# An adaLN transformer block with a mixture of experts on one core: the first batch normalized during the setup, other batch ends, zero rows from DRAM, slot numbers loaded ahead of the transposes

## The chip, the core and the metric

The kernel runs on one core of one Trainium2 chip. The metric is the device time of one execution in microseconds (us). Five engines matter: TensorE (PE, with its weight loads as PEld), VectorE (DVE), ScalarE (ACT), GpSimd (POOL) and SyncE (SP), which only issues DMAs here.

## The reference

Four batches of 512 tokens of width 512 go through attention with low-rank queries and keys, and then through 16 routed experts (four for each token) beside a shared one. Cut to what matters:

```python
mod = (silu(c) @ wmod).reshape(4, 6, 1, 512)
sa, ca, ga, sb, cb, gb = (mod[:, i] for i in range(6))   # ga, gb: kept away from zero
h = layernorm(x) * (1 + ca) + sa
q_latent, kv_latent = h @ wq_down, h @ wkv_down          # 192 and 128 wide
q = [q_latent @ wq_up, rope(q_latent @ wq_rope)]         # 16 heads, 128 + 64
k = [kv_latent @ wk_up, rope(h @ wk_rope)];  v = kv_latent @ wv_up
x = x + ga * (softmax(causal(q @ k.T * scale)) @ v) @ wo
h = layernorm(x) * (1 + cb) + sb
top_vals, top_idx = top_k(softmax(h @ router_w.T), 4)    # renormalized
routed = sum over the four: weight * (silu(h @ w_gate[e]) * (h @ w_up[e])) @ w_down[e]
shared = (silu(h @ sh_gate) * (h @ sh_up)) @ sh_down
x = x + gb * (routed + sigmoid(h @ sh_gate_w) * shared)
```

## The kernel before

Every f32 product is three matmuls of a high and a low part (`three`, L64 to L68), so one product of 512 columns is a triple L66, L67, L68. The program has four parts that follow one another, with a barrier between them.

**Setup** (`setup_block`, 0 to some 99 us). The weights come in, and for each head the up and down projections are multiplied with one another; DVE copies a head's transposes (`head_T`, L355) and splits products, ACT takes high parts, POOL splits the rope weights (L186 to L191), and SP stores each finished head into scratch in DRAM (`scratch_head_w`).

**Attention** (`attention_block`, some 99 to 1115 us). A loop over four batches, each with 16 heads in four groups of four. `steps` calls one function `step` on each engine; its argument j runs from 1 to 4 in a group, and PE makes the scores of head k while it transposes the probabilities of head k-1 (`turn_probs`) and multiplies them with the values (`context`). At j = 1 of a later group (`out`) the group before is projected by `wo` into the banks PT and CT (`project_out`) and gated and added to `xt` (`gate_tile`, `add_tile`). The last step of a batch (`tail`) ends the last head, projects the last group and makes the latents of the coming batch out of its normalized tokens `xn`: POOL normalizes them (`normalize_one`, L636), PE transposes them (`turn_x`, L908), DVE modulates them (`take_x`, L1119), and ACT and POOL or DVE split them (`h_high`, `h_low`). The first batch's `xn` is loaded and normalized at the start of this part. In the steps j = 1 to 4 after a batch's first head, the finished rows of the batch before, a tile at each step, are modulated on POOL (`modulate`, L650 and L652), transposed (`turn_rows`, L914, into the bank ROWS), copied by ACT (`rows_taken`, L784 and L786), and multiplied with the router (`router`, L920, into the bank LOGITS). The order on each engine is that of the code, and semaphores join the engines.

SP loads each head's products (`load_head`, into the two buffers of `head_w_in`) two heads ahead, and writes zero rows into the token scratch (`blank`, L567), a sixteenth of them behind each of the last four heads of a batch. All of these are on one DMA queue (q1), which is served in order:

```python
for h in range(9, NH):
    load_head(b, h)
    if h >= NH - 4:
        blank(b, h - (NH - 4))
```

**Shared expert and routing lists** (`shared_block`, to some 1500 us) are not touched.

**Routed experts** (`routed_block`, to some 2115 us). 79 slots of 128 tokens, one expert to a slot, two slots to a turn of a hardware loop (`slots`). PE's `body` makes for slot j: the up products (`up`, L66 to L68 from `wt_hi`), the transposes of the next slot's tokens (`turn`, L2119), the down products of slot j-1, and the transposes of the activation of slot j (`act`, L2153). `up` begins with two register loads, the number of weight pieces that it needs (`slot_needs`) and the buffer that they lie in (`slot_buf`).

## Time and profile before

| what | us |
| --- | --- |
| median of 3 runs (lowest and highest) | 2114.87 (2112.69 to 2118.03) |
| the profiled execution's own time | 2116.45 |
| its span in the trace | 2114.6 |
| PE busy | 1888.9 (89%) |
| DVE, ACT and POOL busy | 1090.1, 633.7 and 920.6 |

The profiled execution lies 1.6 us above the median, and 1.8 us of its time lie outside the span. Its mean granted TensorE clock is 0.952 of full speed. In the trace a time is counted from the span's start. A matmul's row overlaps the one after it, so the pace of PE is the difference of two starts, and "idle before" with a name is the time in which an engine stood until that name was ready.

### The profile page before, as it was taken

The page shows a single profiled execution, that of the slowest core. Times are in us where ns is not written, and L with a number is a line of the kernel's source. Part 1 is how long each engine was busy: PE and PEld are TensorE (multiplying, and loading weights), DVE is VectorE, ACT ScalarE, POOL GpSimd, SP SyncE. Part 2 cuts the span into 40 slices and gives each one's busy share as a digit, 9 for nine tenths or more (in the row PEclk, how much of TensorE's full clock was granted, in tenths as well). Part 3 has the DMA queues.
Part 4 walks back from the last instruction along what each step waited for, and adds up shares of the span by engine and source line. Part 5 has one row for each costly group of instructions (what it writes and reads, how often), then busy time and mean ns, then how long its engine had stood idle before and what let it go on. Part 6 is the DMA issues. An engine that isn't in the chain of part 4 may idle for free. (4 is left out here: it accounts for less than half of the span.)

```text
span 2114.6 us, 32327 instructions
## 1 busy us (share of the span) xinstructions
PE 1888.9 (89%) x9892; PEld 1613.1 (76%) x9893; DVE 1090.1 (52%) x2752; ACT 633.7 (30%) x1476; POOL 920.6 (44%) x883
## 2 busy tenths in 40 slices
PE   6769998999789998999977999999799999999991
PEld 4358876788678876788765788888698888988881
DVE  2547775777558766577654654444422222222224
ACT  0224443444325433344331111111222223222220
POOL 1333334643345335543331145532545455556644
PEclk9979998999899998999987999999999999999996
DMA  9621290327803295232917024421443444346977
GB/s 278 211 71 39 45 109 17 119 84 69 86 33 108 70 94 54 70 95 49 109 61 285 30 87 143 157 92 18 155 166 125 154 159 159 131 148 194 209 152 176
DMA packets 194845, 243.72 MB, mean 115 GB/s; under 512 B 105001, under 2 KB 123305, under 8 KB 192062
## 3 DMA queue, kind: packets, MB, share of 16 engines
q1 hardware_dynamic: 167176, 158.35, 34.0%
q0 software_dynamic: 18880, 74.72, 12.3%
q10 hardware_dynamic: 8698, 9.51, 1.5%
q8 instruction: 48, 0.79, 0.2%
q14 instruction: 43, 0.35, 0.1%
HBM read 155.61 MB, written 86.93 MB: 115 GB/s over the span
## 5 line engine op out<-in xcount | busy, mean ns | idle before, releaser
L66 PE MATMUL ps_routed<-wt_hi,h_tile_hi 128*128 x632 | 212.0, 335 | 22.1 <-issue 15.3
L68 PE MATMUL ps_routed<-wt_hi,h_tile_lo 128*128 x632 | 204.1, 323 | 0.0
L67 PE MATMUL ps_routed<-wt_lo,h_tile_hi 128*128 x632 | 204.0, 323 | 0.0
L677 POOL TENSOR_TENSOR qr_lo<-qr_full,qr_hi 128x512 fp32r<-128x512 f32 x64 | 83.2, 1300 | 262.5 <-DVE qr_hi L1176 262.5
L683 POOL TENSOR_TENSOR xt<-xt,gated 128x512 f32<-128x512 f32 x64 | 82.5, 1291 | 246.4 <-DVE gated L1324 246.4
L803 ACT ACTIVATE pt_hi<-ps_attn 128x128 fp32r<-128x128 f32 (+3 forms) x256 | 109.8, 438 | 262.2 <-PE ps_attn L985 261.8
L809 ACT ACTIVATE probs<-ps_attn,nmx 128x128 f32<-128x128 f32 (+3 forms) x256 | 134.9, 527 | 160.3 <-DVE nmx L1195 158.5
L2172 DVE SCALAR_TENSOR_TENSOR act<-ps_routed,slot_weight,silu 128x352 f32<-128x352 f32 x79 | 46.1, 584 | 243.3 <-PE ps_routed L68 225.5
L1192 DVE CUSTOM_DVE_ANT_0 ps_attn<-ps_attn,mask 128x128 f32<-128x128 f32 (+3 forms) x256 | 126.7, 495 | 66.9 <-PE ps_attn L68 63.0
L2043 POOL TENSOR_TENSOR wt_lo<-raw,wt_hi 128x704 fp32r<-128x704 f32 (+1 forms) x105 | 156.5, 1522 | 0.0
L2040 POOL CAST wt_hi<-raw 128x704 fp32r<-128x704 f32 (+1 forms) x105 | 69.2, 709 | 188.6 <-PE ps_routed L68 186.6
L66 PE MATMUL ps_shared<-h_hi,gu_hi 128*128 128x512 f32 x352 | 138.0, 392 | 14.3 <-POOL gu_lo L1553 14.3
L1165 DVE TENSOR_TENSOR pt_lo<-ps_attn,pt_hi 128x128 fp32r<-128x128 f32 (+3 forms) x256 | 122.8, 483 | 45.6 <-ACT pt_hi L803 44.9
L66 PEld LDWEIGHTS ps_routed<-wt_hi,h_tile_hi 128*128 128x128 f32 x632 | 119.1, 188 | 33.7 <-issue 32.5
L1204 DVE TENSOR_SCALAR probs<-probs,rsum 128x128 f32<-128x128 f32 (+3 forms) x256 | 137.7, 538 | 3.9
L67 PE MATMUL ps_shared<-h_lo,gu_hi 128*128 128x512 f32 x352 | 137.8, 392 | 0.0
L68 PE MATMUL ps_shared<-h_hi,gu_lo 128*128 128x512 f32 x352 | 137.7, 391 | 0.0
L2055 POOL DMA_INDIRECT acc<-scratch_xs,rank_slot x64 | 100.1, 1564 | 65.3 <-DMA scratch_xs<-y 34.8
L985 PE MATMUL ps_attn<-ident,probs 128*128 128x128 f32 x640 | 113.2, 282 | 16.2 <-DVE ctx_lo L1165 8.4
L67 PEld LDWEIGHTS ps_routed<-wt_lo,h_tile_hi 128*128 128x128 f32 x632 | 119.4, 189 | 0.0
L68 PEld LDWEIGHTS ps_routed<-wt_hi,h_tile_lo 128*128 128x128 f32 x632 | 119.2, 189 | 0.0
L2177 DVE TENSOR_TENSOR a_lo<-ps_routed,a_hi 128x384 fp32r<-128x384 f32 x79 | 44.1, 558 | 143.0 <-ACT a_hi L2098 141.2
(291 smaller groups left out, 5192.9 us busy)
## 6 DMA issues: line engine op xcount, KB each, us to landing
raw<-in_w_exp POOLq DMA_DIRECT2D x14, 2176.0 KB, 8.5
head_w_in<-scratch_head_w SPq DMA_DIRECT2D x64, 384.0 KB, 3.3
scratch_xs<-zeros SPq DMA_DIRECT2D x16, 1320.0 KB, 22.1
rows_in<-scratch_xs SPq DMA_DIRECT2D x80, 256.0 KB
scratch_xs<-y SPq DMA_DIRECT2D x79, 256.0 KB
wmod<-in_wmod ACTq DMA_DIRECT2D x6, 1024.0 KB, 8.6
scratch_head_w<-head_w SPq DMA_DIRECT2D x16, 384.0 KB, 2.9
raw<-in_w_sgu SPq DMA_DIRECT2D x5, 1024.0 KB
```

Of the source, the lines that this page charges most:

```text
L66: nc.tensor.matmul(out, w_hi, x_hi, start=start, stop=False)
L67: nc.tensor.matmul(out, w_hi, x_lo, start=False, stop=False)
L68: return nc.tensor.matmul(out, w_lo, x_hi, start=False, stop=stop)
L677: nc.gpsimd.tensor_tensor(qr_lo[:, par, :], qr_full[:, :], r32(qr_hi[:, par, :]), ALU.subtract).then_inc(qr_lo_ready, 1)
L803: nc.scalar.activation(pt_hi[:, 0:i + 1, i * P:(i + 1) * P], ps[:, TURN[i], 0:(i + 1) * P].rearrange("p (k q) -> p k q", q=P), ACT.Copy).t ...
L809: nc.scalar.activation(probs[:, par, i, 0:(i + 1) * P], ps[:, S0 + i, 0:(i + 1) * P], ACT.Exp, bias=nmx[:, par, i:i + 1], scale=SCALE, acc ...
L985: last = nc.tensor.transpose(ps[:, TURN[i], c * P:(c + 1) * P], probs[:, par, i, c * P:(c + 1) * P], t["ident"][:, :])
L1165: nc.vector.tensor_tensor(out, bank, r32(hi), ALU.subtract).then_inc(ready, 1)
L1192: nc.vector.tensor_tensor_reduce(scores, scores, t["mask"][:, (TT - 1 - i) * P:], 1.0, MASKED, ALU.add, ALU.max, mx[:, par, i:i + 1]).then ...
L1204: nc.vector.tensor_scalar(probs[:, par, i, 0:(i + 1) * P], probs[:, par, i, 0:(i + 1) * P], rsum[:, par, i:i + 1], None, ALU.mult).then_in ...
L2043: nc.gpsimd.tensor_tensor(wt_lo[:, buf, cols], raw[e % 2][:, cols], r32(wt_hi[:, buf, cols]), ALU.subtract).then_inc(w_lo_ready, 1)
L2055: nc.gpsimd.indirect_dma_start(acc[:, i, :], None, d["xs"], bass.IndirectOffsetOnAxis(ap=t["rank_slot"][:, i, rank:rank + 1], axis=0), com ...
```

## The change

Four pieces, each in its own place.

1. The first batch's `xn` is loaded in the setup (the buffer moves to the outer block), its statistics stand on DVE at head 12, the square root on ACT at head 13, the reciprocal on DVE at head 14, and the four normalizing instructions on POOL at the end of the setup. The same work leaves the start of the attention part.
2. The zero rows are copied from a DRAM input `blank` of zeros, in place of a broadcast of a small SBUF tile `zeros`.
3. Batch ends: POOL's `normalize_one` moves from j = 2 to the end of the additions of j = 1. `project_last` takes the place of `project_out` in the tail step: it writes the four tiles into four banks, and nine matmuls (the first three heads) of tiles 0 and 1 each go ahead of the last `context`. DVE's and ACT's order in the tail changes. In the next batch's steps 1 to 4 `turn_rows` stands at the start of the step (in place of behind score 0), the router behind score 1 (in place of behind score 3).
4. PE's register loads for a slot stand ahead of the transposes of the activation of the slot before, in place of behind them.

```diff
@@ setup_block, SP, behind the last load of wo @@
+            sp.dma_start(xn[:, :, :], d["x"][0].rearrange("(t p) n -> p t n", p=P)).then_inc(x_there, 16)
...
@@ setup_block, POOL, behind the last head @@
+            pool.wait_ge(x_stats_ready, 2 * TT + 1)
+            for i in range(TT):
+                nc.gpsimd.tensor_scalar(xn[:, i, :], xn[:, i, :], x_mv[:, i, 0:1], x_std[:, i:i + 1],
+                                        ALU.subtract, ALU.mult)
...
@@ setup_block, ACT @@
+                if h == NH - 3:
+                    act.wait_ge(x_stats_ready, 2 * TT)
+                    nc.scalar.activation(x_std[:, :], x_mv[:, :, 1], ACT.Sqrt, bias=t["eps"][:, :]).then_inc(x_std_ready, 1)
...
@@ setup_block, DVE @@
+                if h == NH - 4:
+                    dve.wait_ge(x_there, 16)
+                    for i in range(TT):
+                        nc.vector.bn_stats(x_stats[:, i, :], xn[:, i, :]).then_inc(x_stats_ready, 1)
...
+                if h == NH - 2:
+                    dve.wait_ge(x_std_ready, 1)
+                    nc.vector.reciprocal(x_std[:, :], x_std[:, :]).then_inc(x_stats_ready, 1)
...
@@ attention_block, SP, blank @@
-                sp.dma_start(d["xs"][first:first + each * P].rearrange("(p s) (c n) -> p (s c) n", p=P, n=ZW),
-                             zeros[:, :].unsqueeze(1).to_broadcast([P, each * 2 * KC, ZW])).then_inc(blank_stored, 16)
+                sp.dma_start(d["xs"][first:first + each * P], d["blank"]).then_inc(blank_stored, 16)
...
-            load_xn(0)
...
@@ POOL, step @@
+                if out and coming:
+                    normalize_one(coming)
...
-                if coming and ending and j == 2:
-                    normalize_one(coming)
...
-            normalize_one(0)
...
@@ ACT, step @@
+                if rows_of is not None:
+                    rows_taken(rows_of, j - 1, ROWS)
                 if not first:
                     probs_high(b, k - 1, 0)
...
@@ PE @@
+            def project_last(b, tile, heads):
+                n = at_head(b, NH)
+                q = slice(tile * P, (tile + 1) * P)
+                bank = LAST_OUT[tile]
+                if heads[0] == 0:
+                    pe.wait_ge(wo_ready, n * 2)
...
@@ PE, tail step @@
-                    for i in range(TT):
-                        turn_probs(b, k - 1, old, i)
+                    turn_probs(b, k - 1, old, 0)
+                    turn_probs(b, k - 1, old, 1)
+                    project_last(b, 0, range(HG - 1))
+                    turn_probs(b, k - 1, old, 2)
+                    turn_probs(b, k - 1, old, 3)
+                    project_last(b, 1, range(HG - 1))
                     context(b, k - 1)
                     if coming:
                         project(coming, 0)
-                    project_out(b, k)
+                    for tile in range(TT):
+                        project_last(b, tile, range(HG - 1 if tile < 2 else 0, HG))
...
@@ PE, step @@
+                if rows_of is not None:
+                    after(pe, qc_lo_ready, at_head(b, k) + 1)
+                    turn_rows(rows_of, j - 1, ROWS)
                 if not last:
                     rope_query(b, k + 1, new)
                 score(b, k, cur, 0, first)
...
@@ DVE, tail step @@
                     probs_low(b, k - 1, 0)
+                    probs_low(b, k - 1, 1)
                     if coming:
                         take_x(coming, 3)
-                    probs_low(b, k - 1, 1)
                     probs_low(b, k - 1, 2)
+                    probs_low(b, k - 1, 3)
                     if coming:
                         h_low(coming, 2)
-                    probs_low(b, k - 1, 3)
...
@@ routed_block, PE @@
             def body(j, par, first=False, ending=False, last=False):
-                up(j, par)
+                needs, buf = needed(j), buffer(j)
+                if not first:
+                    turn_act(j - 1)
+                up(j, par, needs, buf)
                 if not last:
                     turn(j + 1, 1 - par)
                 if not first:
                     down(j - 1, 1 - par)
-                after(pe, act_ready, j + 1)
-                for c in range(NI):
-                    ins = nc.tensor.transpose(ps[:, A, c * P:(c + 1) * P], act[:, c * P:(c + 1) * P], ident[:, :])
-                ins.then_inc(act_T, 1)
```

How the change moves instructions at three places. On PE in the routed part, at the end of one slot and the start of the next (L2153 are the transposes of the activation, the TENSOR_LOAD rows the register loads; ISA and REGISTER_ALU rows are checks and address arithmetic), it stood before:

```order
L68 MATMUL ps_routed<-wt_hi,a_lo 128x512
L1958 REGISTER_ALU
L2153 MATMUL ps_routed<-ident_moe,act 128x128 x3
L2124 ISA
L2124 TENSOR_LOAD slot_needs
L2124 ISA x2
L2111 REGISTER_ALU
L2111 TENSOR_LOAD slot_buf
L2111 ISA x2
L1958 REGISTER_ALU
L66 ISA
L66 MATMUL ps_routed<-wt_hi,h_tile_hi 128x352
```

and now (the lines are those of the changed kernel, L65 for L66, L2160 for L2124, L2147 for L2111, L2165 for L2153):

```order
L67 MATMUL ps_routed<-wt_hi,a_lo 128x512
L2160 ISA
L2160 TENSOR_LOAD slot_needs
L2160 ISA x2
L2147 REGISTER_ALU
L2147 TENSOR_LOAD slot_buf
L2147 ISA x2
L1994 REGISTER_ALU
L2165 MATMUL ps_routed<-ident_moe,act 128x128 x3
L65 ISA
L65 MATMUL ps_routed<-wt_hi,h_tile_hi 128x352
```

Both loads moved from between the transposes and the first up product to ahead of the transposes.

On POOL at the last group of a batch (`xt` is the residual, `qr_lo` the low part of the rope queries, `wo_hi` and `wo_lo` the split output weights) it stood before:

```order
L683 TENSOR_TENSOR xt<-xt,gated 128x512 x4
L677 TENSOR_TENSOR qr_lo<-qr_full,qr_hi 128x512 x2
L636 TENSOR_SCALAR xn<-xn,mv,rstd 128x512 x4
L691 CAST wo_hi<-wo_full 128x512
L693 TENSOR_TENSOR wo_lo<-wo_full,wo_hi 128x512
```

and now (L703 for L683, L697 for L677, L656 for L636):

```order
L703 TENSOR_TENSOR xt<-xt,gated 128x512 x4
L697 TENSOR_TENSOR qr_lo<-qr_full,qr_hi 128x512
L656 TENSOR_SCALAR xn<-xn,mv,rstd 128x512 x4
L697 TENSOR_TENSOR qr_lo<-qr_full,qr_hi 128x512
L711 CAST wo_hi<-wo_full 128x512
```

The four normalizing instructions moved ahead of one head's low part of the rope queries.

On PE at the end of step 0 and the start of step j = 1 of a later batch (`xn` here are the rows of the batch before) it stood before:

```order
L66 MATMUL ps_attn<-kr_hi,qr_hi 128x256
L67 MATMUL ps_attn<-kr_lo,qr_hi 128x256
L68 MATMUL ps_attn<-kr_hi,qr_lo 128x256
L914 MATMUL ps_attn<-ident,xn 128x128 x4
L985 MATMUL ps_attn<-ident,probs 128x128
```

and now:

```order
L67 MATMUL ps_attn<-kr_hi,qr_lo 128x512
L930 MATMUL ps_attn<-ident,xn 128x128 x4
L65 MATMUL ps_attn<-q_hi,head_w_in 128x512
L66 MATMUL ps_attn<-q_lo,head_w_in 128x512
L67 MATMUL ps_attn<-q_hi,head_w_in 128x512
L960 MATMUL ps_attn<-q_hi,head_w_in 128x512
L962 MATMUL ps_attn<-q_lo,head_w_in 128x512
L65 MATMUL ps_attn<-kv_hi,qc_hi 128x256
```

The transposes of the rows (L930) moved ahead of the next head's rope query (the five matmuls from `head_w_in`) and of score 0.

## Rows read from the trace of the kernel before

**Rows 1.** Waits of PE over the whole span: us in total, times, longest us.

```profile
PE ps_attn L908 <- POOL xn L636: 33.7, 13, 17.8
PE ps_attn L66 <- DMA head_w_in<-scratch_head_w: 19.1, 4, 6.6
PE ps_routed L66 <- issue: 15.3, 41, 1.8
...
PE ps_attn L66 <- ACT h_hi_tile L786: 6.3, 12, 0.5
```

**Rows 2.** Timeline, start of attention: start, us, instruction, idle before it and releaser.

```profile
94.03 0.60 POOL L191 TENSOR_TENSOR head_w<-wqr,head_w 128x64 fp32r<-128x64 f32 x2
...
99.28 0.20 POOL L739 MEMSET pt_hi<- 128x128 f32 x1 [0.91 <-POOLq L498]
...
109.18 8.28 POOL L636 TENSOR_SCALAR xn<-xn,mv,rstd 128x512 f32<-128x512 f32 x4 [9.55 <-DVE rstd L1111]
...
104.79 0.69 DVE L1105 BATCH_NORM_STATS2 stats<-xn 128x6 f32<-128x512 f32 x1 [10.09 <-DMA xn<-in_x]
...
118.03 1.66 DVE L1119 TENSOR_SCALAR full<-ps_attn,mod 128x512 f32<-128x512 f32 x2 [8.96 <-PE ps_attn L908]
```

**Rows 3.** Windows, setup: length, PE, PEld, DVE, ACT, POOL, clock, DMA share, GB/s.

```profile
25.00:30.00 5.00, 5.00 (x25) 5.00 (x25) 0.00 (x0) 0.00 (x0) 0.00 (x0) 1.00 1.05 373
```

**Rows 4.** The page's DMA issues: count, KB each, median us from issue to landing.

```profile
raw<-in_w_exp POOLq DMA_DIRECT2D x14, 2176.0 KB, 8.5
head_w_in<-scratch_head_w SPq DMA_DIRECT2D x64, 384.0 KB, 3.3
scratch_xs<-zeros SPq DMA_DIRECT2D x16, 1320.0 KB, 22.1
```

**Rows 5.** Windows at the end of the first batch.

```profile
265.00:320.00 55.00, 50.43 (x272) 43.39 (x271) 39.31 (x125) 23.63 (x60) 18.22 (x16) 0.94 1.25 105
289.90:296.70 6.80, 4.78 (x17) 4.30 (x18) 0.78 (x4) 0.23 (x1) 0.00 (x0) 0.50 1.36 102
334.30:341.10 6.80, 6.14 (x39) 5.13 (x37) 6.43 (x18) 4.84 (x13) 3.10 (x4) 1.00 0.00 0
```

**Rows 6.** Timeline of PE at the end of the first batch.

```profile
328.48 0.47 PE L908 MATMUL ps_attn<-ident,xn 128*128 128x128 f32 x1 [1.89 <-POOL xn L636]
330.54 1.33 PE L908 MATMUL ps_attn<-ident,xn 128*128 128x128 f32 x5 [1.58 <-POOL xn L636]
...
347.94 0.79 PE L994 MATMUL ps_attn<-pt_hi,v_hi 128*128 128x512 f32 x1 [1.50 <-DVE pt_lo L1165]
```

**Rows 7.** Timeline of PE and POOL, second batch, steps 0 and 1.

```profile
386.19 0.40 PE L66 MATMUL ps_attn<-q_hi,head_w_in 128*128 128x512 f32 x1
...
388.69 0.39 PE L66 MATMUL ps_attn<-kv_hi,qc_hi 128*128 128x256 f32 x1 [1.19 <-DVE qc_lo L1165]
...
390.60 0.63 PE L914 MATMUL ps_attn<-ident,xn 128*128 128x128 f32 x4 [0.93 <-POOL xn L652]
...
389.19 1.27 POOL L652 TENSOR_TENSOR xn<-xn,mod 128x512 f32<-128x512 f32 x1
```

**Rows 8.** Timeline of PE and DVE between two slots of the routed part.

```profile
1528.83 0.39 PE L68 MATMUL ps_routed<-wt_hi,a_lo 128*128 x1
...
1530.46 0.49 PE L2153 MATMUL ps_routed<-ident_moe,act 128*128 128x128 f32 x3
1531.24 0.42 PE L66 MATMUL ps_routed<-wt_hi,h_tile_hi 128*128 x1 [0.28 <-issue]
...
1528.23 0.58 DVE L2172 SCALAR_TENSOR_TENSOR act<-ps_routed,slot_weight,silu 128x352 f32<-128x352 f32 x1 [2.76 <-PE ps_routed L68]
```

**Rows 9.** Timeline of POOL and DVE, last group of the first batch.

```profile
322.04 8.45 POOL L636 TENSOR_SCALAR xn<-xn,mv,rstd 128x512 f32<-128x512 f32 x4
...
323.45 0.82 DVE L1204 TENSOR_SCALAR probs<-probs,rsum 128x256 f32<-128x256 f32 x1
...
339.68 0.36 DVE L1204 TENSOR_SCALAR probs<-probs,rsum 128x256 f32<-128x256 f32 x1
```

More of the change, by code:

```diff
@@ L54 @@
 XW = H + E
-ZW = XW // (2 * KC)
 NBUF = 3
@@ L500, in _ @@
             def _(pool):
-                nc.gpsimd.memset(zeros[:, :], 0.0)
                 for semaphore in seeded:
@@ L527, in norm_one @@
         def norm_one(b):
-            return 2 * b if b > 0 else 1
+            return 2 * b - 1
         def norm_two(b):
-            return 3 + 2 * b if b < B - 1 else 2 + 2 * b
+            return 2 + 2 * b if b < B - 1 else 1 + 2 * b
         def normed_one(b):
-            return TT * (2 * b - 1) if b > 0 else 0
+            return TT * (2 * b - 2)
         def normed_two(b):
-            return TT * (2 * b + 2)
+            return TT * (2 * b + 1)
         def at_head(b, k):
@@ L825, in step @@
                     if coming:
-                        deviation(0, slice(0, TT), 2 * TT * coming)
+                        deviation(0, slice(0, TT), 2 * TT * coming - TT)
                         load_table(ACT.Exp)
@@ L847, in step @@
                         latent_high(coming, 1)
-                        deviation(1, slice(0, TT), 2 * TT * coming + TT)
+                        deviation(1, slice(0, TT), 2 * TT * coming)
                         load_table(ACT.Exp)
@@ L879, in step @@
                 exps(b, k, cur, 3)
-                if rows_of is not None:
-                    take_logits(rows_of, j - 1)
                 if not first:
                     context_high(b, k, j)
-            deviation(0, slice(0, TT), TT)
-            load_table(ACT.Exp)
             for c in range(KC):
@@ L905, in turn_x @@
                     for i in range(TT):
-                        if c == 0:
+                        if c == 0 and b > 0:
                             pe.wait_ge(xn_ready, normed_one(b) + i + 1)
@@ L1017, in project_out @@
                     last.then_inc(out_mm, 1)
+            def project_last(b, tile, heads):
[4 more added lines that the diff above has]
+                    pe.wait_ge(wo_ready, n * 2)
+                    if tile < 2:
+                        after(pe, exp_done, n * TT - 1 + tile)
+                for j in heads:
+                    after(pe, ctx_lo_ready, n - HG + j + 1)
+                    nc.tensor.matmul(ps[:, bank, :], ctx_hi[:, j, q], wo_hi[:, j, :], start=(j == 0), stop=False)
+                    nc.tensor.matmul(ps[:, bank, :], ctx_hi[:, j, q], wo_lo[:, j, :], start=False, stop=False)
+                    last = nc.tensor.matmul(ps[:, bank, :], ctx_lo[:, j, q], wo_hi[:, j, :], start=False,
+                                            stop=(j == HG - 1))
+                    if j == HG - 1:
+                        last.then_inc(out_mm, 1)
             def latents_and_queries(b, some):
@@ L1066, in step @@
                     turn_values(b)
-                if rows_of is not None:
-                    if j == 1:
-                        after(pe, gated_ready, b * NH)
-                    turn_rows(rows_of, j - 1, ROWS)
+                if rows_of is not None and j == 1:
+                    after(pe, gated_ready, b * NH)
                 if last and coming:
@@ L1075, in step @@
                 score(b, k, cur, 1, first)
+                if rows_of is not None:
+                    router(rows_of, j - 1)
                 if not first:
@@ L1144, in row_statistics @@
                 dve.wait_ge(x_added, b * NH + NH - HG + tile + 1)
-                statistics(xt, 1, tile, TT + 2 * TT * b + (TT if b < B - 1 else 0))
+                statistics(xt, 1, tile, 2 * TT * b + (TT if b < B - 1 else 0))
             def finish_rows(b, tile):
@@ L1217, in step @@
                     if coming:
-                        dve.wait_ge(xn_loaded, 16 * (coming + 1))
+                        dve.wait_ge(xn_loaded, 16 * coming)
                         for i in range(TT):
-                            statistics(xn, 0, i, 2 * TT * coming - TT)
+                            statistics(xn, 0, i, 2 * TT * (coming - 1))
                     for tile in range(TT):
@@ L1256, in step @@
                         for tile in range(TT):
-                            gate_tile(b, k, tile)
+                            gate_tile(b, k, tile, LAST_OUT)
                             if tile >= 1:
@@ L1317, in step, with gate_tile @@
                 normalize(b, k, cur, 3)
-            def gate_tile(b, k, tile):
+            def gate_tile(b, k, tile, banks=(PT, CT, PT, CT)):
                 done = at_head(b, k) - HG + tile
@@ L1323, in gate_tile @@
                     dve.wait_ge(x_added, done - 1)
-                nc.vector.tensor_tensor(gated[:, tile % 2, :], ps[:, PT + tile % 2, :], ga_b[:, :],
+                nc.vector.tensor_tensor(gated[:, tile % 2, :], ps[:, banks[tile], :], ga_b[:, :],
                                         ALU.mult).then_inc(gated_ready, 1)
@@ L1328, in gates_there @@
                 dve.wait_ge(ga_loaded, 16 * (b + 1))
-            dve.wait_ge(xn_loaded, 16)
-            for i in range(TT):
-                statistics(xn, 0, i, 0)
-            inverse(0, slice(0, TT), 1)
             for c in range(KC):
@@ L2121, in turn, with needed, turn_act, up @@
                 last.then_inc(turned, 1)
-            def up(j, par):
-                needs = pe.value_load(t["slot_needs"][0:1, bass.ds(j, 1)], min_val=len(PIECES), max_val=E * len(PIECES))
-                buf = buffer(j)
+            def needed(j):
+                return pe.value_load(t["slot_needs"][0:1, bass.ds(j, 1)], min_val=len(PIECES), max_val=E * len(PIECES))
+            def turn_act(j):
+                after(pe, act_ready, j + 1)
+                for c in range(NI):
+                    ins = nc.tensor.transpose(ps[:, A, c * P:(c + 1) * P], act[:, c * P:(c + 1) * P], ident[:, :])
+                ins.then_inc(act_T, 1)
+            def up(j, par, needs, buf):
                 hold(pe, w_lo_ready, needs, passed)
```

46 lines of the change are left out of this document (27 added, 19 removed).

## The prediction

> **What bounds the kernel now.** PE is busy for 89% of the span, so I read the waits of PE first, over the whole span [rows 1]: what can be won is what PE stands still for, and what it does at the lower clock behind a stop. Four waits there belong to the change: the normalized tokens (33.7 us), the head weights out of DRAM (19.1), "issue" in the routed part (15.3: PE waits for nothing but its own sequencer), and the router's copies (6.3). Then I read the timelines round those places [rows 2, 6 to 8], the windows [rows 3, 5] for clock and DMA load, and the DMA issues [rows 4]. No difference under 0.3% (6.3 us) can be told from no change by a measurement of this kernel.
>
> **First batch in the setup.** Now the setup's last POOL instruction ends at 94.6, attention starts at 99.28, the statistics wait 10.09 us for the tokens and start at 104.79, and DVE's first modulation is at 118.03 [rows 2]. Afterwards DVE has four pairs of statistics more at head 12. A pair takes some 0.9 us (0.69 for the first half, the rest an estimate), 3.6 together; DVE is not dense in the setup, and I take 2.4 of it as delay of the last heads, so POOL's last rope instruction ends near 97.0. The square root and the reciprocal fall between heads and are done by then. POOL normalizes for 8.28 [rows 2], to 105.3. The last head's store is hidden under that. The barrier and the first memset then take about 1.3, so PE transposes from 106.6 and the first modulation starts at 107.9, 10.1 earlier. The removed memset lies beside the barrier: nothing. Against that stands the load, 1024 KB on SP's queue ahead of nothing but the head stores, in a stretch in which the DMA engines run full at 373 GB/s [rows 3]: 2.8 us, if ACT's weight pieces on the other queue are held up by all of it. Bounds: 0, if it shares nothing, and 5.6, twice that. I take 2.8, as that window is the very stretch. **Term: -7** (-11 to -3).
>
> **Zero rows.** Each of 16 broadcasts takes 22.1 us to land, and a head load of 384 KB, 3.3 at other times, queues behind one [rows 4]. Over 265 to 320 the DMA share is above 1 while only 105 GB/s move [rows 5]: the engines are full of small packets, four times 1320 KB in some 55 us, or 14 us of engine time each. Once in a batch a head load comes too late: 19.1 us in four waits [rows 1]. Behind each, PE runs 6.8 us at a clock of 0.5 (1.2 GHz in place of 2.4) [rows 5]; the 4.78 us of work in it would take half of that at full clock, so some 2.3 are lost, 9 in four. Now the copy has 32 runs of 42 KB. The trace has no DRAM to DRAM copy of such runs; the nearest row is the expert weights, 2176 KB in 8.5 us [rows 4], and the other end is a copy as slow as the broadcast. Since the runs are long as those of the weights, I take under 10 us: the load behind it lands in time, and nothing else is late there, as its neighbours at other heads never wait. **Term: -28** (-30 to 0; the loss that a copy slower than the broadcast would bring is the rival on that side).
>
> **Batch ends.** There are three with a batch coming. (a) POOL's normalization stood behind a wait for j = 2 and was late for the transposes: 1.89 and 1.58 us and a little before them [rows 6], 3.7. It now starts one head earlier, and these waits go. The next rope query's low part stands behind it on POOL, but comes a head later, which is no less than the four instructions take (8.45 [rows 9]). (b) 18 output matmuls (4.2 us at 0.233, from the seven starts between 1528.83 and 1530.46 [rows 8]) now fill the waits ahead of the last context, in which PE stood for the last probabilities. They wait in turn for the split `wo` of all four heads; behind that wait the remaining transposes and the context are queued. POOL ends that split earlier too, as its normalization is out of the way. (c) DVE is dense there (6.43 of 6.80 us [rows 5]), and its last probabilities, for which PE waits 1.50 [rows 6], are no longer behind another low part: 1.0. Sum 9 for a batch end, 27 for three, and 1.5 at the last one.
>
> Against it: in step j = 1 of the coming batch the row transposes now stand first. PE comes there at 386.19, and POOL's modulation of the first tile ends at 390.46 [rows 7], so PE and behind it the rope query and score 0 wait 4.3 in place of the 1.19 and 0.93 that vanish: 2.1 more, and likely a lower clock behind it, some 2 (2.3 above). In steps 2 to 4 the transposes wait for that head's content query's low part, an estimate of 0.6 to 1.3 each, against 0.52 for the router's copies, four in a batch [rows 1], which the router's new place takes away: 0.3 net. That is 4.4 a batch, 13 for three. **Term: -27 - 1.5 + 13 = -15.5** (-27 to +2).
>
> **Slot numbers.** Between two slots the three transposes start at 1530.46 and the first up matmul at 1531.24, 0.78 later; three transposes alone take some 0.35, so 0.4 is lost while the sequencer branches, loads two registers and checks them [rows 8]. It starts on that only when the activation is there, at 1528.81, although PE's queue then still holds products to 1530.46. With the loads ahead of that wait, they run beside the products. 39 turns of the loop by 0.42 are 16.4, and some late slots lose about 2 more (the longest stop of the 41 is 1.8 [rows 1]): 18, of which the waits show 15.3 as "issue" and the modelled ends of products hide the rest. Bounds: 0, if the sequencer comes to the loads no sooner, and 19. I take 18, since 2.4 us of issue then have 1.65 of PE's queue and the time ahead of 1528.81 beside them. **Term: -18.** The rest of a slot is PE's own products, so nothing else is late.
>
> **Sum.** -7 - 28 - 15.5 - 18 = -68.5 from the profiled 2116.45 is 2048; the median stands 1.6 lower, so I say **2047**.
>
> **A rule weighed.** The moved normalization lies beside DVE's dense work. Beside it a DVE instruction that takes 0.36 alone took 0.82, and POOL's four took 8.45 [rows 9] against 8.28 with DVE idle [rows 2]: DVE pays, POOL hardly. The Trainium skill (SBUF — State Buffer, on the shared port pair) says that GpSimd and some VectorE forms exclude one another for a whole instruction; the trace agrees with that in kind. By that rule at its worst the sum would be the 2059 of the first rival, by the rows it is 2047.
>
> **Rivals.**
> - *Shared port (0.05):* DVE's probabilities in the out step are held up by 0.5 each under the four normalizing instructions, and up to eight of them end PE's waits: +4 a batch end, +12: 2059. Against it: PE waits in the last group for other things, and DVE has slack in the out step.
> - *The row transposes eat the batch ends (0.12):* the stall at j = 1 is as long as computed, and steps 2 to 4 stall and lower the clock as well: 9 a batch, 27, so that the batch ends give nothing: 2062. For it: PE reaches j = 1 at 386.19, long before 390.46 [rows 7].
> - *The copy is no faster (0.08):* it takes as much engine time as the broadcast, and the head loads stall as now: 2047 + 28 = 2075. Against it: 42 KB runs.
> - *The loads don't come sooner (0.07):* 2047 + 18 = 2065. The sequencer would be held in the products' own waits until the activation is there.
> - *Slower (0.03):* the copy is slower than the broadcast. Four copies of 20 us engine time in place of 14 lengthen a batch's queue by 24 us; the fourfold wait of 4.8 becomes 29, +96 in all, against -40.5 of the other parts: 2172. It decides from the point where 16.6 us each eat these 40 (10 a batch). Against it: two times 1320 KB, read and written, at the 373 GB/s of [rows 3] are 7.2 us.
> - *It does not do what it says (0.05):* the transposes of the first batch are gated elsewhere, and the setup's end moves by as much as is won: 2054, inside the range.
>
> **How the numbers follow.** My case, all four parts, has 0.6. Its own bounds (A 4 either way, batch ends -11 to +8, slots to +6) give 2031 to 2062. Taking in the port, the eaten batch ends and the late loads, 2030 to 2070 holds 0.85, and I leave out the slow copies. Faster by more than 0.3% is every case but the slower one and a sliver in which two fail together: 0.95; within 0.3% 0.02; slower 0.03.
>
> **What would show it.** In the changed profile: the first DVE modulation near 111 (108, if the load costs nothing) in place of 118; no wait of PE for `head_w_in`, the copies landing in under 10 us; no wait of `turn_x` for POOL at the batch ends, and output matmuls ahead of the last context; a new wait of PE on POOL's modulation at j = 1 of some 4 us in three batches, with a stretch at clock 0.5 behind it; "issue" in the routed part near zero and a pair of slots some 0.45 shorter. A wait for `head_w_in` that stays, or a first modulation at 118 again, would make me wrong.

## The result and the profile after

The changed kernel takes 2032.25 us (median of 8 runs, 2027.28 to 2033.57), the kernel before 2117.62 beside it: a ratio of 0.9593, with a 95% interval of 0.958 to 0.9606. Forecast was 2047 in a range of 2030 to 2070: the time lies in the range, close to its lower end, and the gain of 85 us is larger than the 68.5 of the sum. The profiled execution took 2032.98 us, 83.5 less than the one of before.

Where these 83.5 us lie is told by starts of the same matmuls in the two traces (the first and last of a batch with `head_w_in`, the first of a stage):

| stretch | before | after | difference | forecast |
| --- | --- | --- | --- | --- |
| start to the first head of batch 0 | 137.6 | 131.1 | -6.4 | -7 |
| heads 13 to 15 of four batches (behind the zero rows) | 172.1 | 144.4 | -27.7 | -28 |
| three batch ends, last head's weights to the next first head's | 161.3 | 130.7 | -30.6 | -27 |
| the steps with the rows of the batch before, three batches | 183.9 | 193.2 | +9.3 | +13 |
| last batch's end | 67.3 | 64.6 | -2.6 | -1.5 |
| shared expert and lists | 374.2 | 375.2 | +1.0 | 0 |
| routed products | 568.3 | 541.8 | -26.5 | -18 |

The waits of PE over the whole span of the changed kernel (us in total, times, longest; lines are its own: L924 is L908 of before, L930 is L914):

```profile
PE ps_attn L930 <- POOL xn L672: 12.7, 3, 4.2
...
PE ps_attn L924 <- POOL pt_lo L759: 8.8, 1, 8.8
...
PE ps_attn L930 <- DVE qc_lo L1203: 7.9, 9, 1.4
```

The four waits of [rows 1] that belong to the change have no row any more. PE's 8.8 us ahead of its first transposes stand under the attention part's first memsets, which POOL makes right behind the four normalizing instructions. The router itself still waits for ACT's copies at the last batch's end, 8.4 us in place of 7.8. The new rows are those that the prediction named: the rows of the batch before wait for POOL's modulation (4.2 in each of three batches) and for the query's low part.

A copy of zero rows now lands in 7.0 us in place of 22.1 [rows 4] (from the page: KB each, us to landing):

```profile
scratch_xs<-in_blank SPq DMA_DIRECT2D x16, 1320.0 KB, 7.0
```

Its timelines (start, us, instruction, idle before), at the start, where [rows 2] showed the first modulation at 118.03:

```profile
38.55 0.28 ACT L234 ACTIVATE head_w<-ps_setup 128x128 fp32r<-128x128 f32 x1 [34.22 <-issue]
...
101.49 8.32 POOL L203 TENSOR_SCALAR xn<-xn,x_mv,x_std 128x512 f32<-128x512 f32 x4
...
112.71 1.66 DVE L1157 TENSOR_SCALAR full<-ps_attn,mod 128x512 f32<-128x512 f32 x2 [9.41 <-PE ps_attn L924]
```

ACT's first product of a head was at 35.81 before, so the load holds it up by 2.7. PE waits 2.66 for a head's transposes (`head_T`) while DVE makes the four statistics at one head. POOL's four instructions start at 101.49, where I had 99.8 (97.0 and the 2.8 of the load). PE's first transposes of the tokens start at 111.56, no earlier than before (111.42). But now they run without a stop, while PE stood three more times there before, 4.7 us together, as POOL normalized beside them tile by tile: that brings the first modulation from 118.03 to 112.71.

At the first batch's end (POOL, then PE; compare [rows 6]):

```profile
299.88 8.44 POOL L656 TENSOR_SCALAR xn<-xn,mv,rstd 128x512 f32<-128x512 f32 x4
```

```profile
313.26 1.03 PE L924 MATMUL ps_attn<-ident,xn 128*128 128x128 f32 x8
...
324.73 0.41 PE L1001 MATMUL ps_attn<-ident,probs 128*128 128x128 f32 x2 [1.71 <-DVE ctx_lo L1203]
326.17 0.50 PE L1045 MATMUL ps_attn<-wo_hi,ctx_hi 128*128 128x512 f32 x1 [1.02 <-POOL wo_lo L713]
```

The eight transposes of the coming tokens follow one another without a stop, as the normalization ended 5 us ahead of them. The output matmuls (L1045) wait 1.02 for the split `wo`; behind them there is no stop any more up to the next batch. In step 1 of the second batch, and its window (length, busy of PE, PEld, DVE, ACT, POOL, clock, DMA share, GB/s):

```profile
369.67 1.09 PE L930 MATMUL ps_attn<-ident,xn 128*128 128x128 f32 x4 [4.22 <-POOL xn L672]
```

```profile
367.60:374.40 6.80, 4.73 (x18) 4.28 (x19) 2.17 (x4) 1.08 (x2) 4.54 (x4) 0.50 0.39 137
```

The wait is the 4.3 of the prediction, and the stretch at a clock of 0.5 is there. Between two slots of the routed part (compare [rows 8]):

```profile
1472.86 0.49 PE L2165 MATMUL ps_routed<-ident_moe,act 128*128 128x128 f32 x3
1473.11 0.41 PE L65 MATMUL ps_routed<-wt_hi,h_tile_hi 128*128 x1
```

From the transposes to the first up product it is 0.25 us now, 0.78 before.

### The profile page after: what moved, and what is told of

Its sections match the earlier page's. It is cut to its first block and busy times, and to the rows that moved or that the text cites. A ratio compares the mean times of both kernels' runs of the same rounds, so it can differ in the third digit from the quotient of the medians.

```text
span 2031.1 us, 32333 instructions
## 1 busy us (share of the span) xinstructions
PE 1855.0 (91%) x9892; PEld 1596.2 (79%) x9893; DVE 1084.0 (53%) x2752; ACT 636.3 (31%) x1475; POOL 923.0 (45%) x882
## 3 DMA queue, kind: packets, MB, share of 16 engines
q1 hardware_dynamic: 85768, 158.35, 23.2%
## 5 line engine op out<-in xcount | busy, mean ns | idle before, releaser
L65 PE MATMUL ps_routed<-wt_hi,h_tile_hi 128*128 x632 | 211.5, 335 | 5.8 <-DVE h_tile_lo L2208 5.8
L66 PE MATMUL ps_routed<-wt_lo,h_tile_hi 128*128 x632 | 204.3, 323 | 0.0
L697 POOL TENSOR_TENSOR qr_lo<-qr_full,qr_hi 128x512 fp32r<-128x512 f32 x64 | 83.1, 1298 | 249.1 <-DVE qr_hi L1214 249.1
L703 POOL TENSOR_TENSOR xt<-xt,gated 128x512 f32<-128x512 f32 x64 | 82.2, 1290 | 200.2 <-DVE gated L1362 200.2
L65 PE MATMUL ps_shared<-h_hi,gu_hi 128*128 128x512 f32 x352 | 138.4, 393 | 14.3 <-POOL gu_lo L1589 14.3
L66 PE MATMUL ps_shared<-h_lo,gu_hi 128*128 128x512 f32 x352 | 138.1, 392 | 0.0
L2091 POOL DMA_INDIRECT acc<-scratch_xs,rank_slot x64 | 100.7, 1573 | 53.9 <-DMA scratch_xs<-y 23.2
L65 PEld LDWEIGHTS ps_routed<-wt_hi,h_tile_hi 128*128 128x128 f32 x632 | 119.8, 189 | 6.7 <-issue 6.6
L66 PEld LDWEIGHTS ps_routed<-wt_lo,h_tile_hi 128*128 128x128 f32 x632 | 120.3, 190 | 0.0
L1001 PE MATMUL ps_attn<-ident,probs 128*128 128x128 f32 x640 | 108.8, 276 | 9.8 <-DVE ctx_lo L1203 6.6
```

The costliest lines, as they stand in the source:

```text
L65: nc.tensor.matmul(out, w_hi, x_hi, start=start, stop=False)
L66: nc.tensor.matmul(out, w_hi, x_lo, start=False, stop=False)
L697: nc.gpsimd.tensor_tensor(qr_lo[:, par, :], qr_full[:, :], r32(qr_hi[:, par, :]), ALU.subtract).then_inc(qr_lo_ready, 1)
L1001: last = nc.tensor.transpose(ps[:, TURN[i], c * P:(c + 1) * P], probs[:, par, i, c * P:(c + 1) * P], t["ident"][:, :])
L2091: nc.gpsimd.indirect_dma_start(acc[:, i, :], None, d["xs"], bass.IndirectOffsetOnAxis(ap=t["rank_slot"][:, i, rank:rank + 1], axis=0), com ...
```

## The experiments

Each run is the changed kernel with one edit (none in the first, three in the last); ratios are to the kernel before on the same chip. There were three chips. The kernel before took 2118.05 us on that of the repeat, the one load, the late load and the joined run, and 2116.05 on that of the old loads, the zeros from SBUF, the old first batch and the old rows. It took 2103.34 on that of the short runs, the late normalization, the old tail and the rows behind the query, so for these four I lean on the traces. Two executions of the same kernel differ by up to some 6 us in their traces (2031.1 and 2024.9 for the changed one), so only marks inside a stretch are compared.

**The kernel itself again.**

> The changed kernel as it is, to have its time on the same chip as the three others: its ratio to the kernel before was 0.959, and the earlier runs were on two chips whose times of the kernel before differ by 0.6%. Theory: 0.959 again. Rival: on a chip where the kernel before is faster by 0.6% the changed one is not, so that the ratio is 0.963 or more.

2029.18 us, 0.9596 (0.9581 to 0.9611), on a chip where the kernel before takes 2118.05: the same ratio. It did not run where the kernel before takes 2103.34. There it can be estimated from three runs below by taking off what their edits cost by the marks: 2052.13 - 20.6, 2047.31 - 15.1 and 2016.07 + 15.4 give 2031.5, 2032.2 and 2031.5. So the estimate speaks for the rival, a ratio of some 0.966 on that chip.

**Register loads behind the transposes again.**

```diff
             def body(j, par, first=False, ending=False, last=False):
-                needs, buf = needed(j), buffer(j)
-                if not first:
-                    turn_act(j - 1)
-                up(j, par, needs, buf)
+                up(j, par)
...
+                after(pe, act_ready, j + 1)
+                for c in range(NI):
```

> The changed kernel with its register loads put back behind the transposes. Theory: the loads alone made the routed part shorter, so all of it comes back: between the two traces the routed part lost 26.5 us (568.3 us from its first to its last matmul before, 541.9 after), so this run takes 2032 + 26 = 2058, and the transposes stand 0.7 us from their start to the first up product again. Rival (the size of the prediction): only the 18 us of idle belong to the loads and the other 8 come from elsewhere, such as another phase of the weights' arrival: 2050.

2058.07 us, 0.9718 (0.9699 to 0.9738): 25.8 more than the changed kernel, as the theory had it; by the marks the routed part is 25.3 longer. Its waits show the row that was gone:

```profile
PE ps_routed L65 <- issue: 13.2, 41, 0.8
```

**Only one of the two loads ahead.**

```diff
-                needs, buf = needed(j), buffer(j)
+                needs = needed(j)
                 if not first:
                     turn_act(j - 1)
+                buf = buffer(j)
```

> The changed kernel with only the load of the count of weight pieces ahead of the transposes, and the load of the buffer's number behind them. Theory: each load with its checks costs the like, so half of the 26 us comes back, 13 more than the changed kernel. Rival: one load is still as long as what PE's queue holds at this place, so nothing comes back (0), or the cost is in stopping at all, so that all of it does (26).

2031.82 us, 0.9601 (0.9586 to 0.9616): nothing comes back. The theory, half for each load, falls, and the first form of the rival holds: the load of the buffer's number, which still waits for the activation, is over before PE has used up its queue. At the end of one turn of the loop the activation is there at 1479.98, the sequencer's rows for this load run from 1480.04 to 1480.78, and PE comes to the transposes at 1481.63. The timeline of PE at another such place:

```profile
1474.93 0.49 PE L2165 MATMUL ps_routed<-ident_moe,act 128*128 128x128 f32 x3
1475.18 0.41 PE L65 MATMUL ps_routed<-wt_hi,h_tile_hi 128*128 x1
```

0.25 again. In the sequencer's rows of the kernel before each load with its check takes some 0.75, and the loop's branch ahead of them 0.4. Between the two slots inside a turn, where both loads stand behind the activation too but no branch does, only 0.04 were lost; at the end of a turn it was 0.52. So the gain is not the time of the loads but what branch and loads together went beyond the products that PE still held: some 2.4 us of issue against 1.65 of queue in [rows 8], of which the transposes cover 0.25. One load less, 0.75, is enough. That it would be so with the other load ahead was not tried.

**Zero rows from SBUF again.**

```diff
-                sp.dma_start(d["xs"][first:first + each * P], d["blank"]).then_inc(blank_stored, 16)
+                sp.dma_start(d["xs"][first:first + each * P].rearrange("(p s) (c n) -> p (s c) n", p=P, n=ZW),
+                             zeros[:, :].unsqueeze(1).to_broadcast([P, each * 2 * KC, ZW])).then_inc(blank_stored, 16)
```

> The changed kernel with the zero rows broadcast from SBUF again. Theory: the head loads queue behind the broadcasts, one wait of 4 to 6 us a batch comes back with a stretch of 6.8 us at half clock behind each: 27.7 us, 2060. Rival: the kernel's other heads now reach PE earlier and the stall is longer or shorter by a few us in each of four batches: 2050 or 2070.

2059.13 us, 0.9739 (0.972 to 0.9759): 26.9 more; by the marks the heads behind the zero rows are 25.3 longer. PE waits for `head_w_in` again:

```profile
PE ps_attn L66 <- DMA head_w_in<-scratch_head_w: 17.4, 4, 5.7
```

**From DRAM, but in short runs.**

```diff
-                sp.dma_start(d["xs"][first:first + each * P], d["blank"]).then_inc(blank_stored, 16)
+                sp.dma_start(d["xs"][first:first + each * P].rearrange("r (c n) -> c r n", n=XW // (2 * KC)),
+                             d["blank"].rearrange("r (c n) -> c r n", n=XW // (2 * KC))).then_inc(blank_stored, 16)
```

> The changed kernel with its zero rows still read from DRAM, but copied in runs of 264 bytes (8 x 640 x 66 elements), the run length of the broadcast before. Theory: the length of the runs made the old copy slow, not the place that it read from: a copy lands in some 22 us again, head loads wait once a batch, and the time is that of the run with the SBUF broadcast, 2059. Rival: reading from SBUF was what cost: copies land in 7 to 10 us and the time is 2032.

2048.77 us, 0.9718 (0.9677 to 0.9758). Its waits:

```profile
PE ps_attn L65 <- DMA head_w_in<-scratch_head_w: 11.6, 4, 4.2
```

The length of the runs matters, as the waits come back without SBUF; but they are 11.6 us, not the 17.4 of the broadcast, and the heads behind the zero rows are 17.3 us longer than the changed kernel's, not 25.3. The queue q1 took 28.1% of the DMA engines' time, 34.0% before and 23.2% in the changed kernel. So the broadcast cost about a third more than these short runs, which neither theory had. What that third is stays open: the edit goes through the rows in another order than the broadcast did (all rows' first 264 bytes, then the next), and not only from another source; the run was on another chip; and its four times spread from 2037.55 to 2054.62, of which the trace is one of the longer. The Trainium skill (DMA: Bandwidth & Descriptors, Specifications) gives 512 bytes as the least transfer for full rate; runs of 264 bytes agree with that here, by 11.6 us of waits.

**First batch at the start of the attention part again.** The edit takes back the load, statistics, root, reciprocal and normalization of the change's first piece.

```diff
-            sp.dma_start(xn[:, :, :], d["x"][0].rearrange("(t p) n -> p t n", p=P)).then_inc(x_there, 16)
...
+            load_xn(0)
```

> The changed kernel with the first batch loaded and normalized at the start of the attention part again. Theory: the first projection comes 5.3 us later and the first head 6.5 us later, as between the two traces, so 2038.5; the setup's last matmul is 9 us earlier. Rival: the setup's delay from the load (2.7 us at ACT's first work) spreads to later parts and there is no gain at all: 2032.

2041.72 us, 0.9644 (0.9626 to 0.9662): 9.5 more. In its trace the first head comes 6.2 later than in the changed one; 3.2 more arise at the second batch end, where that execution has a stretch of 6.8 us at half clock that the changed one's has not. It fits the theory in the place and, within what traces differ by, in the size: in the ten traces with the changed kernel's setup the first head comes at 129.5 to 133.8.

**The load behind head 5's store.**

```diff
-            sp.dma_start(xn[:, :, :], d["x"][0].rearrange("(t p) n -> p t n", p=P)).then_inc(x_there, 16)
...
                     load_wo(sp, h // HG + 2)
+                if h == NMOD - 1:
+                    sp.dma_start(xn[:, :, :], d["x"][0].rearrange("(t p) n -> p t n", p=P)).then_inc(x_there, 16)
```

> The changed kernel with the first batch's tokens loaded behind the store of head 5 in the setup, in place of ahead of the head stores. Theory: the load held up ACT's weight pieces by 2.7 us and what follows by 1.5 more, in the stretch in which the DMA engines are full; later they are not, so all 4.2 come back: ACT's first work is at 35.8 again and the kernel takes 4 us less than the changed one. Rival: the load then holds up the head stores behind it and nothing is won: 0.

2028.51 us, 0.9589 (0.957 to 0.9608), against 0.9596 of the changed kernel beside it: no difference that can be told. The step itself is as expected: ACT starts at 35.59, as early as before, and the first head with its weights comes 3.3 us earlier than in the changed kernel's run beside it (127.0 and 130.2). By the next batch's first head 1.7 are left of that: this execution has a stretch of 3.4 us at half clock at the first batch end, where the other has none. What is won at the start stays below what a batch end varies by.

**Normalization at j = 2 again.**

```diff
-                if out and coming:
-                    normalize_one(coming)
...
+                if coming and ending and j == 2:
+                    normalize_one(coming)
```

> The changed kernel with POOL's normalization of the coming batch at j = 2 again; the new tail stays. Theory: PE's transposes of the coming tokens wait for POOL again, 3.7 us in each of three batch ends, and each stop brings a stretch at half clock (some 2.3 us): 2032 + 11 to 18 = 2043 to 2050. Rival: the new tail's DVE order hides most of it, as DVE is dense between these transposes and the end of the batch: 2034.

2052.13 us, 0.9746 (0.9721 to 0.977), on the faster chip. By the traces the three batch ends are 6.1, 7.3 and 7.2 longer than in the changed kernel, 20.6 in all, above the theory's upper end of 18. PE's timeline at the first of them:

```profile
312.08 0.33 PE L924 MATMUL ps_attn<-ident,xn 128*128 128x128 f32 x1 [1.02 <-POOL xn L656]
314.14 0.33 PE L924 MATMUL ps_attn<-ident,xn 128*128 128x128 f32 x1 [1.73 <-POOL xn L656]
316.20 1.33 PE L924 MATMUL ps_attn<-ident,xn 128*128 128x128 f32 x5 [1.73 <-POOL xn L656]
```

4.5 us of stops, and behind them a window at a lower clock (columns as above):

```profile
317.00:324.00 7.00, 6.61 (x31) 5.91 (x29) 4.62 (x14) 3.37 (x10) 3.00 (x3) 0.68 0.00 1
```

Another stretch of 3.4 us at half clock follows at each of the three batch ends. As the stop for the query's low part gets shorter at the same time (0.38 in place of 1.25), PE's stops at a batch end are 3.3 longer in all. So about half of the 6.9 that a late normalization costs is not stop but clock.

**The old tail.** `project_out` behind the context, the old order on DVE and ACT; the early normalization stays.

```diff
-                    turn_probs(b, k - 1, old, 0)
-                    turn_probs(b, k - 1, old, 1)
-                    project_last(b, 0, range(HG - 1))
...
+                    for i in range(TT):
+                        turn_probs(b, k - 1, old, i)
```

> The changed kernel with the tail step of before (the output projection as one piece behind the context, the old order on DVE and ACT); the early normalization stays. Theory: the three batch ends lose the 4.2 us of output matmuls that fill waits, some 1 us of DVE's order, and a stretch at half clock, 30.6 us of all batch ends less the 11 of the normalization: 2032 + 19 = 2051. Rival: the normalization was the whole of it, and PE only waits elsewhere: 2035.

2047.31 us, 0.9726 (0.97 to 0.9752), on the faster chip. By the traces the three batch ends are 2.9, 5.5 and 4.7 longer, 13.1 together, and the last one 2.0. Less than the theory's 19, far from the rival's 3. With the 20.6 above it makes 33.7 in place of the 30.6 that the two traces show: the two pieces nearly add. PE's stops for the last probabilities are back, at the first batch end:

```profile
325.55 0.52 PE L1002 MATMUL ps_attn<-ident,probs 128*128 128x128 f32 x3 [0.90 <-DVE pt_lo L1180]
...
329.34 0.79 PE L1011 MATMUL ps_attn<-pt_hi,v_hi 128*128 128x512 f32 x1 [1.50 <-DVE pt_lo L1180]
```

With one of 0.68 between them they are 3.1 us, against the 1.02 for `wo` in the changed kernel: some 2 more a batch end. The rest of the 4.4 goes with the clock: these three batch ends have 6.8, 10.2 and 6.8 us at half clock, the changed kernel's 3.4, none and none.

**The old place of the rows.**

```diff
-                if rows_of is not None:
-                    after(pe, qc_lo_ready, at_head(b, k) + 1)
-                    turn_rows(rows_of, j - 1, ROWS)
                 if not last:
                     rope_query(b, k + 1, new)
                 score(b, k, cur, 0, first)
...
+                if rows_of is not None:
+                    if j == 1:
+                        after(pe, gated_ready, b * NH)
+                    turn_rows(rows_of, j - 1, ROWS)
```

> The changed kernel with the rows of the batch before turned behind score 0 and the router behind score 3 again; the rest of the batch ends stays. Theory: the new place costs 9.3 us in three batches (4.2 us of wait for POOL's modulation at j = 1 in place of 2.1, a stretch at lower clock, and 0.6 to 1.4 in each of three steps), so this runs in 2032 - 9 = 2023. Rival: the new place is needed, as the earlier end of the batch leaves the old one with longer waits for the router's copies: 2032 or more.

2020.83 us, 0.9549 (0.9531 to 0.9567): 11.4 less than the changed kernel, faster as forecast. The edit also puts the router, ACT's copies and the router's bank back to where they were. In its trace the three stretches are 3.3, 3.4 and 2.7 shorter, 9.4, what they had lost to a tenth. This part of the change costs time.

**The rows behind the rope query.**

```diff
                 if not last:
                     rope_query(b, k + 1, new)
-                if rows_of is not None:
+                if rows_of is not None and j > 1:
                     after(pe, qc_lo_ready, at_head(b, k) + 1)
                     turn_rows(rows_of, j - 1, ROWS)
                 score(b, k, cur, 0, first)
+                if rows_of is not None and j == 1:
+                    turn_rows(rows_of, j - 1, ROWS)
```

> The changed kernel with the transposes of the rows behind the next head's rope query, and at j = 1 behind score 0 as before; the router stays behind score 1. Theory: at j = 1 the wait for POOL's modulation falls from 4.2 to some 1 us beside the 1.2 for the query's low part, in steps 2 to 4 the five matmuls of the rope query cover the 0.6 to 1.4, and the router's copies are waited for no more: 9.3 us and some 2 of the old place's waits, 2032 - 11 = 2021. Rival: the copies come later than the router behind score 1, which then waits 1 to 2 in each step: 2030.

2016.07 us, 0.958 (0.9555 to 0.9605), on the faster chip, where the ratio tells little. By the traces the three stretches are 6.1, 3.7 and 5.6 shorter than in the changed kernel, 15.4, so better than the old place; the second has 6.8 us at half clock, the other two none. In steps 1 and 2 PE's waits are:

```profile
366.77 0.39 PE L65 MATMUL ps_attn<-kv_hi,qc_hi 128*128 128x256 f32 x1 [1.21 <-DVE qc_lo L1205]
368.59 0.66 PE L930 MATMUL ps_attn<-ident,xn 128*128 128x128 f32 x4 [0.84 <-POOL xn L672]
...
379.46 0.66 PE L930 MATMUL ps_attn<-ident,xn 128*128 128x128 f32 x4 [0.26 <-DVE qc_lo L1205]
```

1.21 and 0.84 in place of 4.22 at step 1, and 0.26 in place of 1.40 at step 2; the router waits 0.36, not the 1 to 2 of the rival.

**Joined.** The last edit, the late load, and DVE's statistics one at each of heads 8 to 11 with the root at head 12:

```diff
-                if h == NH - 4:
+                if NH - 8 <= h < NH - 4:
                     dve.wait_ge(x_there, 16)
-                    for i in range(TT):
+                    for i in range(h - NH + 8, h - NH + 9):
```

> The changed kernel with the rows' transposes behind the rope query (and behind score 0 at j = 1), the late load, the four statistics one at each of heads 8 to 11 and the square root at head 12. Theory: the gains add up: 15 us in the three batches (by the marks of the run with the first alone), 4 by the load, 2.5 of the 3.7 that DVE's statistics in one piece delay the last heads: 2032 - 22 = 2010, 0.949 of the kernel before. Rival: the setup is bound by POOL's and SP's stores of the heads and the second and third give nothing: 2017, 0.952.

2011.49 us, 0.9504 (0.9491 to 0.9517), against 2029.18 of the changed kernel on the same chip: 17.7 less, the fastest of all. Between the two traces the three stretches with the rows are 5.5, 6.1 and 5.6 shorter, 17.2, and the first head comes 3.3 earlier, half of the 6.5 expected of the load and the statistics; two batch ends take 1.6 each back, each with a stretch at half clock that the other execution has not. So the gain is the rows'.

## Why the prediction was right, and where it missed

**First batch.** Term -7, measured -6.4 by the marks and -6.2 by those of the run that undoes it; as the first head varies by some 4 us between executions, the agreement to a few tenths is luck. The load cost 2.7 at ACT's first work, where I had 2.8, and 1.7 to 5.6 in the ten traces with this setup. The statistics delayed the last heads: the delay grows from 5.5 at head 11 to 9.2 at the setup's last matmul, by 3.7 where I took 2.4 (2.3 to 4.5 in the ten). Of the 5.5, the load explains 2.7; the run without load and statistics is 2.1 late at head 11 as well, so the rest is not shown to be theirs. From POOL's last normalization to PE's transposes it was 1.75, where I had 1.3.

**Zero rows.** Term -28, measured -27.7 and, undone, -26.9. The copy landed in 7.0 us; the loads wait nowhere. The price of the clock behind each stop, 2.3, was right: 27.7 less the 19.1 of waits is 2.2 for each of the four. That the broadcast costs more than runs of the same length from DRAM was not in it, and not needed.

**Batch ends.** Term -15.5, measured -23.9: the mechanism was right, and sizes were off. The -27 of three batch ends came near the -30.6 in part by luck, as two misses went opposite ways. Step (a) was mis-sized: I took the stops for the normalized tokens alone, 3.7 a batch end, and they cost 6.9 (20.6 in three), as each also brought a stretch at the lower clock. I had read that price from the same views at the zero rows and used it for the new wait, but not for the stops that vanish. Before there are ten stretches of 6.8 us at half clock between 130 and 1070 us, four behind the head weights and six at the batch ends. In the changed kernel there are four, two of 6.8 and two of 3.4, of which one lies at a batch end. Steps (b) and (c) together were taken at 5.2 and gave 4.4, but of that only some 2 are stops. The 4.2 us of moved matmuls had 3.1 of waits to fill, the 1.0 of step (c) among them, and 1.0 came back as the wait for `wo`; the rest is clock again. Over the three batch ends PE's stops fell from 31.4 to 14.5 us, and its time at half clock from 41.1 to 3.4.

The other size is the cost of the rows, 9.3 in place of 13. PE's stops in these steps grow from 5.3 to 7.9 us a batch, 2.6 where I had 2.4, and the wait at j = 1 is 4.2 as computed. The clock was to cost 2 more; of that 0.7 is left, and 0.1 in the batch with the shorter stretch. PE's busy time there is 56.0 before, 56.7 with 6.8 us at half clock, and 54.8 in the batches of the last two runs that have none. So the stretch costs some 1.9, and the new order gives 1.2 back. Which part of it does, such as the router's new place, no run shows.

**Slot numbers.** Term -18, measured -26.5, and -25.8 by undoing it. Here the step that failed is "three transposes alone take some 0.35, so 0.4 is lost": the first up product follows the transposes by 0.25, so a turn of the loop lost 0.52, not 0.42; the places inside a turn lost 0.04 each, and the late slots, which stand longer for "issue", some 5 in all. That the loads would run beside PE's products was right, and the run with one load tells why: it is not their length but the excess of branch and loads over the queue.

**Rivals.** The row transposes did cost, but a third of what the rival had; the copy is faster; the loads come sooner; and a slower kernel was never near. That the setup's end would move by as much as is won holds for PE's first transposes alone (111.56 and 111.42): behind them 5.3 are won. The shared port: POOL's four instructions took 8.44 in their new place, and a DVE instruction beside them 0.88 where the like took 0.41 with POOL idle before. It does lengthen one wait of PE's, though not under the normalization. The probabilities ahead of the query's low part at the end of a batch take 1.22, beside POOL's split of `wo` (310.31 to 311.59), which comes earlier now; before it was 0.82 [rows 9]:

```profile
310.52 1.22 DVE L1242 TENSOR_SCALAR probs<-probs,rsum 128x256 f32<-128x256 f32 x1
```

PE's wait for that low part is 1.25 in place of 0.84, so 0.4 a batch end and not the rival's four. What the Trainium skill (SBUF — State Buffer, on the shared port pair) says of exclusion agrees with these rows.

The bounds of my own case, as they are listed, add up to 2065 at the upper end and not to 2062; the range does not hang on it.

## What to carry to other kernels

The stops of PE behind the head weights and at the batch ends cost their length and then a stretch at the lower clock (the short ones between slots did not, the clock was 1.00 there): look for both in the trace, and price both, for the stops that a change takes away as much as for those that it adds. The register loads in PE's sequencer cost only what went, with the loop's branch, beyond the products that the engine still held, so compare such issue with that queue before moving code. And where a change wins in three places and pays in a fourth, undo that one alone: here the new place of the rows cost 9 us, and a third place won 15 in its stead.

## What the runs showed that was not expected

One of the two register loads behind the transposes costs nothing, both cost 26 us over 79 slots, most of it at the ends of the loop's turns. Short runs copied from DRAM made PE wait 11.6 us, runs of the same length broadcast from SBUF 17.4; the order of the writes and the chip differ too, so why stays open. And on one chip the kernel before ran in 2103.34 us, 0.6% less than on the others, while the estimate for the changed kernel there is no lower than elsewhere; no trace of the kernel before was taken on it, so what differs stays open. The stretches at half clock are not the same in each execution of one kernel: the changed one has one of 3.4 us at the first batch end in its first trace and none in its second, after the same stops within 0.1 us, which is some 1.6 us each time.
